# A decoder layer's two-tap convolution as three half-length products, two batches at a time, with the weight parts made during the attention

## The edit

For an output row, the even and the odd features are y0 = W0 a + W1 b and y1 = W0 b + W1 c, with a, b, c neighbouring columns. The new kernel makes three products on half the columns, W0 (a-b), (W0+W1) b and W1 (c-b); the first plus the second is y0, the second plus the third is y1. Two batches' half rows (256 columns each) stand side by side, so a matmul still has 512 columns. There are 9 matmuls for each of 4 blocks c in each of 16 tiles, twice; before there were 6, four times.

The parts of W0, W0+W1 and W1 are made once by GpSimd in the attention, one of 16 tiles in each pass over four slots, and kept in DRAM; a tile has 1.5 MB and is loaded twice over the kernel, into two buffers. The data's differences and their parts are made once for a pair of batches. The sums y0 and y1 are made by VectorE when it adds the gate's input: two instructions of 1024 elements for two batches. Gates are handled in tiles of 128x1024, in place. The loops over batches are gone: `finish` is written out, with an order of its own for the second pair's output product, and the ternary product (one PSUM bank, one tile in each convolution step) belongs to the same pair.

```diff
+                def tap_parts(w):
+                    pool.wait_ge(taps_in, w * DMA + DMA)
+                    pool.wait_ge(wide_out, w * DMA + DMA)
+                    hi, lo = wide[:, 0:3:2, 0, :], wide[:, 0:3:2, 1, :]
+                    nc.gpsimd.tensor_copy(hi, taps[:]).then_inc(taps_hi, 1)
+                    pool.wait_ge(taps_hi, w + 1)
+                    nc.gpsimd.tensor_tensor(lo, taps[:], hi.bitcast(F32), ALU.subtract).then_inc(taps_lo, 1)
+                def both_parts(w):
+                    hi, lo = wide[:, 1, 0, :], wide[:, 1, 1, :]
+                    nc.gpsimd.tensor_tensor(both[:], taps[:, 0, :], taps[:, 1, :], ALU.add).then_inc(both_made, 1)
...
+                    nc.gpsimd.tensor_copy(hi, both[:]).then_inc(both_hi, 1)
...
+                    nc.gpsimd.tensor_tensor(lo, both[:], hi.bitcast(F32), ALU.subtract).then_inc(wide_made, 1)
...
             @block.sync
+                def load_w(n):
+                    sp.dma_start(cw[n % 2][:].rearrange("p v a c n -> p (v a c n)").bitcast(F32), cw_scr[n % CONVS])\
+                        .then_inc(cw_in[n % 2], DMA)
+                def convs(p):
+                    for s in range(CONVS):
+                        if p * CONVS + s + 2 < 2 * CONVS and s + 2 < CONVS:
+                            sp.wait_ge(conv_full, p * CONVS + s + 1)
+                            load_w(p * CONVS + s + 2)
...
             @block.tensor
-                            for c in range(KC):
-                                if w == 0:
-                                    pe.wait_ge(x1_lo, b * KC + c + 1)
-                                mm = product3(nc, bank[2 + g], [
-                                    (cwh[w % 4][:, tap * KC + c, :], cwl[w % 4][:, tap * KC + c, :],
-                                     x1h[:, c, tap:tap + F], x1l[:, c, tap:tap + F])
-                                    for tap in range(2)], c == 0, c == KC - 1)
+                def convs(p):
+                    for s in range(CONVS):
+                        n = p * CONVS + s
+                        ffn_part(p, s)
+                        if s < 2:
+                            pe.wait_ge(wo_out, p * TILES + TILES - 1 + s)
+                        else:
+                            pe.wait_ge(gate_in, n - 1)
+                        pe.wait_ge(cw_in[n % 2], (n // 2 + 1) * DMA)
+                        into = (mem["pair"][s % 2][:, 0:HALF], bank[4 + s % 2], mem["pair"][s % 2][:, HALF:2 * HALF])
+                        for c in range(KC):
+                            if s == 0:
+                                pe.wait_ge(wx_made, p * KC + c + 1)
+                            for v in range(3):
+                                mm = product3(nc, into[v], [
+                                    (cw[n % 2][:, v, 0, c, :], cw[n % 2][:, v, 1, c, :],
+                                     wx[v][0][:, c, :, :].rearrange("p b i -> p (b i)"),
+                                     wx[v][1][:, c, :, :].rearrange("p b i -> p (b i)"))], c == 0, c == KC - 1)
+                        mm.then_inc(conv_full, 1)
...
             @block.vector
-                            V.tensor_tensor(gin[g][:], bank[2 + g], gin[g][:], ALU.add).then_inc(gate_in, 1)
+                        both = gin[:, g, :, :].rearrange("p b (i e) -> p b i e", e=2)
+                        steps.done(V.tensor_tensor(
+                            both, bank[4 + s % 2].rearrange("p (b i a) -> p b i a", b=2, a=1).broadcast_to([P, 2, HF, 2]),
+                            both, ALU.add))
+                        V.tensor_tensor(both, mem["pair"][s % 2][:].rearrange("p (e b i) -> p b i e", e=2, b=2), both,
+                                        ALU.add).then_inc(gate_in, 1)
...
+                        if g >= 2:
+                            for bi in range(2):
+                                value, t = (gin[:, 0, bi, :], KC + m) if g == 2 else (gin[:, 3, bi, :], m)
+                                def source(dst):
+                                    steps.done(V.tensor_tensor(dst, value, x_at(bi, t), ALU.add))
+                                start_norm(source, "ch"[g - 2], p, m, bi)
+                        ffn_part(p, s)
+
+                wo_stage(0)
+                convs(0)
+                wo_stage(1)
+                convs(1)
+                for s in range(CONVS, CONVS + 5):
+                    ffn_part(1, s)
```

More of the change, by code:

```diff
@@ L292, in attend @@
         waited = sem("waited")
+        taps_in = sem("taps_in")
+        taps_hi = sem("taps_hi")
+        taps_lo = sem("taps_lo")
+        both_made = sem("both_made")
+        both_hi = sem("both_hi")
+        wide_made = sem("wide_made")
+        wide_out = late["cw_stored"]
         u_stored = norm["u_stored"]
@@ L363, in _ @@
                 sp.wait_ge(v_ready, SLOTS)
-                sp.dma_start(late["x2"][:, 0:KC, :], wo_t.rearrange("(c p) n -> p c n", p=P)).then_inc(late["wo_in"], DMA)
-                sp.wait_ge(norm["parts_stored"], PAIRS // B * PART_STORES + DMA)
-                for n in range(2 * KC):
+                sp.dma_start(late["wo_raw"][:], wo_t.rearrange("(c p) n -> p c n", p=P)).then_inc(late["wo_in"], DMA)
+                sp.wait_ge(norm["parts_stored"], PAIRS // 2 * PART_STORES + DMA)
+                for n in range(2):
                     load_o(sp, late, on_scr, 0, n)
@@ L652, in done, with finish, wo_tile, ffn_tile @@
         self.engine.wait_ge(self.sem, self.base + self.n)
-def finish(nc, mem, us_scr, r_scr, on_scr, norm, late, x_nat, ctx_in, wo_b, conv_w, conv_b, z0, tern_t, ffn_b, act_scale, out):
+def finish(nc, mem, us_scr, r_scr, on_scr, cw_scr, norm, late, x_nat, ctx_in, wo_b, conv_b, z0, tern_t, ffn_b, act_scale, out):
     TT = S // P
+    HF = F // 2
     GATES = (0, 2, 3, 1)
     CONVS = 4 * KC
-    CHUNKS = 2 * KC
+    TILES = 2 * TT
     RING = 4
-    DC = 2 * HEADS * HALF // P
-    LAST = B - 1
+    WO_BANKS = (0, 1, 4, 2, 3, 5)
+    ORDER = (tuple(range(TILES)), (0, 1, 2, 4, 5, 6, 3, 8, 9, 7, 10, 11, 12, 13, 14, 15))
+    FFN_AFTER = ({}, {1: 16, 3: 17, 5: 18, 7: 19, 8: 20})
+    FFN_SLOT = ({}, {0: 16, 2: 17, 5: 18, 7: 19, 9: 20, 10: 21})
+    X_AT = {2: 9, 6: 12, 7: 10, 9: 13, 10: 11, 11: 14, 14: 15}
+    def wo_tile(pos):
+        return pos // 4 % 2, pos % 4 + (KC if pos < 8 else 0)
+    def ffn_tile(q):
+        return q % 2, q // 4 + (KC if q % 4 < 2 else 0)
+    def ffn_of(bi, t):
+        return 4 * (t % KC) + (0 if t >= KC else 2) + bi
+    place = {}
+    def takes(*key):
+        place[key] = len(place)
+    for p in range(2):
+        for i, pos in enumerate(ORDER[p]):
+            takes("wo", p, pos)
+            if i in FFN_AFTER[p]:
+                takes("ffn", p - 1, FFN_AFTER[p][i] - 5)
+        for s in range(CONVS + (5 if p else 0)):
+            if s < CONVS and s % 4 >= 2:
+                for bi in range(2):
+                    takes("ch"[s % 4 - 2], p, s // 4, bi)
+            if s >= 5:
+                takes("ffn", p, s - 5)
+    added = {(0, pos): pos for pos in range(TILES)}
+    for q in tuple(range(9)) + tuple(X_AT.values()):
+        added[(1, q)] = len(added)
+    def x2_place(p, q):
+        bi, t = ffn_tile(q)
+        return place["c" if t >= KC else "h", p, t % KC, bi]
     with ExitStack() as ctx:
@@ L673, in finish @@
         sem = lambda name: ctx.enter_context(nc.semaphore(name))
[L674 to L677, removed]
+        woh, wol, oh, ol, gin = late["wo_hi"], late["wo_lo"], late["o_hi"], late["o_lo"], late["gates"]
+        yo = norm["u"]
+        yq = [norm["o"], norm["den"]]
+        x1 = sb("x1", [P, 2, TT, F + 1], F32)
+        wx = [[sb(f"x_wino{v}{part}", [P, KC, 2, HF], F32R) for part in range(PARTS)] for v in range(3)]
+        cw = [sb(f"conv_w{i}", [P, 3, PARTS, KC, P], F32R) for i in range(2)]
         wob = sb("wo_bias", [P, F], F32)
@@ L681, in finish @@
         cb = sb("conv_bias", [P, CONVS], F32)
-        x1 = sb("x1", [P, TT, F + 1], F32)
-        x1h = sb("x1_hi", [P, KC, F + 1], F32R)
-        x1l = sb("x1_lo", [P, KC, F + 1], F32R)
         y = [sb(f"y{i}", [P, F], F32) for i in range(RING)]
[L686 to L693, removed]
+        xi = [sb(f"x_int{i}", [P, F], BF16) for i in range(2)]
         xit = [sb(f"x_int_t{i}", [P, KC, P], BF16) for i in range(2)]
-        yo = [sb(f"y_out{i}", [P, F], F32) for i in range(2)]
         wt = sb("tern", [P, KC, F], BF16)
@@ L781, in load_w, with load_x, next_x, load_ctx @@
[L781 to L785, removed]
+                def load_x(p, bi, t):
+                    sp.dma_start(x_at(bi, t), x_nat[2 * p + bi, t * P:(t + 1) * P, :]).then_inc(x_in[bi * TT + t], DMA)
+                def next_x(q):
+                    sp.wait_ge(ffn_out, q + 1)
+                    load_x(1, *ffn_tile(q))
+                def load_ctx(p, m, g):
+                    row = (GATES[g] * KC + m) * P
+                    sp.dma_start(gin[:, g, :, :], ctx_in[2 * p:2 * p + 2, row:row + P, :].rearrange("b p f -> p b f"))\
+                        .then_inc(c_in[g], DMA)
```

(172 more changed lines are left out.)

621 lines of the change are left out of this document (249 added, 372 removed).

## What the kernel has to compute

```python
x = _layernorm(x + attention(x))                       # (4, 1024, 512)
z1h, z1c = x[:, :512], x[:, 512:]
z0c  = concat([z0[:, 512:], z1c], axis=2)[:, :, :-1]
xp   = concat([z0[:, :512], z1h], axis=2)              # (4, 512, 513)
out  = ctx + conv(xp, weight) + bias                   # weight (2048, 512, 2)
it, ot, gt, ft = split(out, 4, axis=1)
it, ot, gt, ft = sigmoid(it), sigmoid(ot), tanh(gt), sigmoid(ft)
ct = ft * z0c + it * gt
ht = ot * tanh(ct)
x = _layernorm(x + concat([ht, ct], axis=1))
x_dq = clip(round(x / scale), -127, 127) * scale
x = _layernorm(x + x_dq @ (ternary - 1).T + ffn_bias)
```

## The kernel as it stood

| what | value |
|---|---|
| time, median of 3 | 2329.92 us |
| the profiled execution's own time | 2322.11 us |
| its span | 2320.4 us |
| TensorE busy | 2196.6 us (95%) |
| VectorE busy | 1666.1 us (72%) |
| ScalarE busy | 1378.5 us (59%) |
| GpSimd busy | 527.1 us (23%) |
| mean granted TensorE clock | 0.97 |

### One profiled run, no edit

One profiled execution on the slowest core, in us unless ns is written; L12 is line 12 of the kernel. 1 busy time (PEld: TensorE's weight loads), 2 busy tenths in 40 slices (PEclk: granted clock), 3 DMA queues, 4 the chain that ended last, 5 costly groups with the idle time before them and its releaser, 6 DMA issues. The chain is left out here.

```text
span 2320.4 us, 41687 instructions
## 1 busy us (share of the span) xinstructions
PE 2196.6 (95%) x11688; PEld 1261.3 (54%) x11688; DVE 1666.1 (72%) x1709; ACT 1378.5 (59%) x2501; POOL 527.1 (23%) x942
## 2 busy tenths in 40 slices
PE   8999987999999999999999999999987989889895
PEld 4788873444444444444444444444436867667673
DVE  3333337888999999999999999999934456756564
ACT  0112112877888888888888888888873434444343
POOL 0000000011111111111111111111116566755654
PEclk9999995999999999999999999999998999999997
DMA  4355536434444454444544544445445534435331
GB/s 150 107 165 154 153 115 77 82 91 97 97 95 102 86 101 97 94 98 91 104 95 92 98 98 91 103 87 101 84 150 171 197 121 168 163 131 181 100 132 46
DMA packets 207248, 264.91 MB, mean 114 GB/s; under 512 B 106448, under 2 KB 106448, under 8 KB 201040
## 3 DMA queue, kind: packets, MB, share of 16 engines
q1 hardware_dynamic: 207184, 264.14, 45.8%
HBM read 185.90 MB, written 76.02 MB: 113 GB/s over the span
## 5 line engine op out<-in xcount | busy, mean ns | idle before, releaser
L488 DVE TENSOR_REDUCE neg_max<-psum 128x1 f32<-128x1024 f32 x1024 | 1204.8, 1219 | 140.8 <-PE psum L376 140.7
L468 ACT ACTIVATE probs<-psum 128x512 f32<-128x512 f32 x2048 | 1065.9, 605 | 312.0 <-PE psum L394 311.5
L394 PE MATMUL psum<-q_op,k_op 50*128 50x512 f32 x2048 | 757.6, 451 | 7.3 <-ACT probs L468 5.2
L394 PEld LDWEIGHTS psum<-q_op,k_op 50*128 50x128 f32 x2048 | 355.0, 192 | 584.6 <-ACT probs L468 574.6
L376 PE MATMUL psum<-k_op,q_op 48*128 48x512 f32 x2048 | 630.8, 488 | 21.8 <-DMA k_op<-qk_parts_dram 14.3
L403 PE MATMUL psum<-probs,v_op 128*32 128x512 f32 x4096 | 547.3, 606 | 1.6
L376 PEld LDWEIGHTS psum<-k_op,q_op 48*128 48x128 f32 x2048 | 388.9, 315 | 51.1 <-DVE neg_max L488 19.1
L535 POOL CAST neg_max_parts<-neg_max 128x8 fp32r<-128x8 f32 x128 | 24.2, 189 | 911.6 <-DVE neg_max L488 911.6
L149 PE MATMUL psum<-x_hi,conv_w_hi 128*128 128x512 f32 x512 | 211.3, 413 | 11.6 <-DVE x_lo L1165 11.6
L149 PE MATMUL psum<-x_lo,conv_w_hi 128*128 128x512 f32 x512 | 205.8, 402 | 0.0
L149 PE MATMUL psum<-x_hi,conv_w_lo 128*128 128x512 f32 x512 | 205.6, 402 | 0.0
(11 more groups left out here) (93 smaller groups left out, 1916.6 us busy)
## 6 DMA issues: line engine op xcount, KB each, us to landing
q_op<-qk_parts_dram SPq DMA_DIRECT2D x384, 128.0 KB, 3.7
qk_parts_dram<-qk_parts SPq DMA_DIRECT2D x128, 256.0 KB, 3.1
conv_w_raw<-in_conv_w_dram SPq DMA_DIRECT2D x64, 512.0 KB, 3.3
k_op<-qk_parts_dram SPq DMA_DIRECT2D x384, 64.0 KB, 3.6
attended_dram<-out SPq DMA_DIRECT2D x64, 256.0 KB, 2.1
attended_parts_dram<-o_parts SPq DMA_DIRECT2D x128, 128.0 KB, 2.1
gate_in<-in_ctx_dram SPq DMA_DIRECT2D x64, 256.0 KB, 3.5
x_block<-in_x_t_dram SPq DMA_DIRECT2D x8, 1024.0 KB, 6.4
```

The source lines that it names most:

```text
L394: nc.tensor.matmul(s2_bank[cell % RING], kop[i][r, j // 2, n // 2 * P:(n // 2 + 1) * P], qop[i][r, j // 2, j % 2 * HALF:(j % 2 + 1) * HALF ...
L468: nc.scalar.activation(probs[n % DEEP][:, j, :], s2_bank[cell % RING], ACT.Exp, scale=SCALE).then_inc(exp_done, 1)
L488: nc.vector.tensor_reduce(mx[b][:, t:t + 1], s1_bank[t % 2][:], AX_X, ALU.max, negate=True).then_inc(maxed, 1)
```

## Expected

TensorE was taken to set the pace of the output stage. From 2330 us: 90 less for matmuls, 5 less for hand-overs, plus 15 for late VectorE, 5 for loads, 2 for attention, giving 2257 us, range 2225 to 2300.

## Measured

The edit saved 3.6% of the run time.

The changed kernel took 2243.11 us, the median of four runs (2237.79 to 2249.80); the kernel before took 2328.43 us beside it. The ratio is 0.9637, with a 95% interval of 0.9605 to 0.9669: 85 us less.

What follows compares the result with a forecast made beforehand.

Steps and rivals of the forecast that it cites:

- late steps: Convolution steps in the output stage in which VectorE is late and TensorE waits: 15 us charged.
- all the rest: Everything but matmuls and late VectorE steps: 5 us back at output-product holes, 5 us charged for loads, 2 us for attention.
- TensorE sheds 90 us of matmuls: Output stage: 384 convolution matmuls fewer, at 0.234 us each, remove 90 us of TensorE work.
- all of it on the path: Output stage: the whole 90 us of removed convolution matmuls was claimed to shorten the time.
- a near tie: Convolution step for two batches: VectorE some 9 to 10 us, TensorE with its ternary tile about 10 us.
- Weight parts: GpSimd's work moved into the attention: some 8 us in each of 16 passes, off the path, 2 us allowed.
- Hand-overs: TensorE holes between output product and convolution: two of 15 us instead of four of 8.5, giving back 4 to 5 us.
- Transfers: Loads in a convolution step: about 2.6 MB, 7.4 us at 354 GB/s, some collisions near output products; 5 us charged.
- The strongest way to the other side: Convolution loads get only about 200 GB/s: step 13 us, 96 us over forecast, 2350 us; no separate chance given.

## Review

### Why the prediction was right in its total, and wrong in two of its terms

The forecast was 2257 us within 2225 to 2300, and faster with a chance of 0.93; the kernel took 2243.11 us. The total came out by luck, because two errors cancelled. For the matmuls, less the time of late steps, 75 us were forecast and 47 measured, 28 us too many. For all the rest a loss of 2 us was forecast and a gain of 38 us measured, 40 us too few.

**The main cause.** Of the 85 us, about 47 come from the 384 convolution matmuls left out, and about 38 from the rest of the change, mostly from weight parts no longer made beside the convolution. With the new kernel given as many matmuls as a direct convolution (one product done twice) the time was 2288.84 us beside 2322.87 us for the kernel before, ratio 0.9847; its output stage took 546.4 us, against 499.7 us with the change and 585.3 us before. In the kernel before, leaving out the weight parts alone (after the first four tiles) gave 2296.49 us, ratio 0.9876, and an output stage 30.0 us shorter; that they weigh as much in the new kernel is inferred from this. The 9 us between these two kernels (555.3 and 546.4 us) are what the rest of the change brings at equal matmul counts. They don't lie in waits: TensorE's list has 48 us without the weight parts and 53 us with the matmuls put back. Some 6 us, by my estimate, are the pace of the convolution matmuls, 0.230 us instead of 0.234 (48 of them in 11.18 us, and 60 starts in 13.81 us), over 1536 of them; why they follow one another quicker no run shows.

**TensorE sheds 90 us of matmuls: right as a count, and close as a pace.** A matmul of 512 columns took 0.234 us before and 0.230 after, 36 of them in 8.46 us. What failed is "all of it on the path", together with the charge of only 15 us for steps in which VectorE is late. Putting the matmuls back cost 47 us, so 43 us of the 90 were given back: 26 us of them in waits (80 us by the list with the change, 53 with the matmuls put back), the rest not in waits, and TensorE's work at the lower clock after a wait is a part of it. Four steps took 42.9 us, where four steps without a wait take 37.5 us (9.37 each). The row block's third tile starts a chain of some 14.5 us: two additions of 1.2 us, the gate's activation of 1.2 us, three instructions of 1.2 us for the cell, statistics, reciprocal deviations and the ternary work, and TensorE has 9.4 us of work to put beside it. Waits of 2.84 us for the one PSUM bank of the ternary product follow, and a granted clock of 0.91 over 20 us stretches with such a wait: behind it the ternary product's four matmuls took 1.86 us instead of 1.04, and the tile's 36 took 8.85 us instead of 8.46. With the cell's arithmetic cut to 16 columns four steps took 38.8 us and the output stage fell by 39 us (the time to 2208.81 us). With a third of the convolution's passes left out instead, a step still took 9.4 us, where the tile's matmuls want 5.6 and the ternary ones 1.1, and the stage fell by 40 us for another 90 us of matmuls.

The prediction had this comparison in it, "a near tie" of 9 to 10 us for VectorE against 10 us for TensorE. It read the tie from sums of busy time. TensorE's was fair, 9.37 us in a step. VectorE's was too high: it is busy for 7.8 us in a step (7.7 in the kernel with a third of the passes left out), which would be no tie. What does take 9.4 us a step is the chain through VectorE, ScalarE and the ternary bank, which that sum leaves out. Two sides of 9.4 us each, the one spread unevenly over four steps and both joined by one bank and two buffers, made a step of 10.7 us.

**Weight parts: the term that was missing.** The prediction counted their move to the attention as 2 us of cost (measured: the attention ended 1.3 us later, with 6.3 us of GpSimd's work in each of 16 passes) and as relief only for the cell's product, without a number for the time. In fact their removal was worth 30 us of output stage in the kernel before, and 30.5 us when GpSimd's share alone was left out (by the ratios of the times 29 and 18 us). A part of the price is seen on VectorE: with GpSimd's 2.4 us instruction running, a product of 512 elements took 2.25 us instead of 0.69, and ended 0.5 us after GpSimd did. Over the output stage the cell's three instructions averaged 1.41, 1.09 and 1.05 us; without GpSimd's share all had 0.69. That lengthened the chain from gate to ternary input. Without GpSimd's share TensorE's six waits of about 2 us for `x_int_t`, the turned input of the ternary product, vanished from the row blocks, and those at three hand-overs fell from 9.2, 8.5 and 7.5 us to 6.2, 6.3 and 5.7 (46.0 us of these waits in all before, 26.4 without). The Trainium skill, page "SBUF — State Buffer", section "SBUF: two separate sides", states that a VectorE instruction with two SBUF inputs and a GpSimd instruction that reads SBUF exclude each other for a whole instruction. The trace agrees: the 2.25 us product ended 0.54 us after GpSimd did at 1972.19 us, within the 0.69 us that it takes alone. How much of the gain is this exclusion, and how much the order in GpSimd's own queue, no run here separates.

The Trainium skill, page "VectorE: DVE Perf Modes", section on the TRN2 errata, gives (N + 151) / 0.96 ns for an fp32 `tensor_tensor` add, 691 ns for 512 elements and, by an estimate from this formula, 1224 ns for 1024. The trace agrees where GpSimd is out of the way: 692 ns and 1225 ns. Where it is not, the measured mean of 1414 ns is twice the formula, and that is the sign to look for.

**Hand-overs: the right direction, too small.** I charged two holes of 15 us in place of four of 8.5, a gain of 4 to 5 us. By the list of gaps TensorE waited 10.2 and 7.1 us at the two hand-overs after, and 11.6, 9.2, 8.5 and 7.5 us at the four before: 19 us less. Part of that went into new waits at the first ternary product of each pair (5.2 and 5.6 us), so it is not a clean gain.

**Transfers: right.** The charge of 5 us was borne out: the output product waited 7.2 us for its operand instead of 3.6, and the convolution 0.5 us for weights. The strongest way to the other side, loads so slow that a step takes 13 us, did not come: 1.5 MB landed in 7.1 us, within the step of 9.4 us, and from 1860 to 1960 us the transfers ran at 231 GB/s, 2.5 MB in a step of 10.7 us. In the kernel with a third of the passes left out, with steps of 9.4 us, TensorE did wait 7.2 us for weights.

### What to carry to other kernels

When the busiest engine's work and the chain beside it are equally long per step (here 9.4 us each), expect more than either (here 10.7 us). A sum of busy time doesn't show such a tie: follow the chain from the fullest step of the cycle to where the busiest engine needs it, and compare it with the work that can stand beside it. When GpSimd does wide work beside VectorE, compare VectorE's durations for one shape with the shortest in the trace; the excess is a price, even if TensorE never waits for GpSimd. And after a change that does two things, put one of them back: a total that fits can be two errors.

### What the runs showed that I had not expected

GpSimd's 101 us of added work in the attention cost next to nothing there (1.3 us) while 144 us of such work cost 30 us in the output stage. VectorE's reductions in the attention read PSUM alone, and their mean stayed at 1219 ns in both kernels; the instructions that were stretched had their inputs in SBUF. So such work was nearly free beside one stage and not beside another. That the place of the inputs makes the difference fits these rows, but no run here tested it.
